# Eight x quarter slots, an earlier sum of squares and eight keys-only tiles first in an attention-plus-FFN layer

### What does this kernel compute?

```python
n = layernorm(x)
q = rope(rmsnorm(n @ Wq.T, q_norm_w)); k = rope(rmsnorm(n @ Wk.T, k_norm_w)); v = n @ Wv.T
att = 50 * tanh(q @ k.T / sqrt(128) / 50)          # causal mask, 4 query heads share a key head
x = x + softmax(att) @ v @ Wo.T + bo
h = layernorm(x)
w = top-2 expert weights of sigmoid(h @ W_router)
gate, up = h @ W_gate + lora(h, w), h @ W_up + lora(h, w)
hidden = silu(gate) * up
out = x + hidden @ W_down + lora(hidden, w)
```

### Which lines change?

Three things. During the projections x has eight quarter slots, the two new ones in a buffer `xe` that shares its place with buffers of the second pass; there the six slots of `xq` are used again, with semaphores of their own, and the stages that write over `xe` wait until the last quarter is normalised. The sum of squares of a unit is issued on VectorE ahead of its rotation, and the scaling on GpSimd one part earlier. `EARLY`, the number of keys-only tiles ahead of the first own tile, is 8; tiles 8 to 11 of the kind "o" then each stand before their "q" tile.

```diff
-EARLY = 12
+EARLY = 8
 LATE = 4
...
+        xe = sb(s1, "xe", [128, 2 * 512], F32)
...
-            if n >= 6:
-                e.wait_ge(nrm, n - 5)
-                if n - 6 >= 4 * NT:
-                    e.wait_ge(x1_st[n % 6], 16 * x1_count(n - 6))
-            e.dma_start(xq[:, (n % 6) * 512:(n % 6) * 512 + 512], src).then_inc(x_ld[n % 6], 16)
+            if n < 4 * NT:
+                if n >= 8:
+                    e.wait_ge(nrm, n - 7)
+                e.dma_start(xs(n), src).then_inc(x_ld[n % 8], 16)
+            else:
+                m = n - 4 * NT
+                if m >= 6:
+                    e.wait_ge(nrm, n - 5)
+                    e.wait_ge(x1_st[m % 6], 16 * x1_count(n - 6))
+                else:
+                    e.wait_ge(nrm, 4 * NT - 8 + m + 1)
+                e.dma_start(xs(n), src).then_inc(x2_ld[m % 6], 16)
+
+        def xs(n):
+            k = n % 8 if n < 4 * NT else (n - 4 * NT) % 6
+            return xq[:, k * 512:(k + 1) * 512] if k < 6 else xe[:, (k - 6) * 512:(k - 5) * 512]
...
-            for n in range(6, 9):
+            for n in range(4, 11):
                 x_load(e, n)
...
-                            for n in range(4 * i + 10, 4 * i + 13):
-                                x_load(e, n)
+                            for n in range(4 * i + 12, 4 * i + 15):
+                                if n < 4 * NT + 6:
+                                    x_load(e, n)
                 elif kind == "x" and it[2] == 0:
-                    x_load(e, 4 * it[1] + 9)
+                    if 4 * it[1] + 11 < 4 * NT + 6:
+                        x_load(e, 4 * it[1] + 11)
...
+                    e.wait_ge(nrm, 4 * NT)
...
-                if kind == "m" and it[2] == 2 and it[1] > 0 and UNITS[it[1] - 1][0] != "v":
+                if kind == "m" and it[2] == 1 and it[1] > 0 and UNITS[it[1] - 1][0] != "v":
                     rms_scale(e, it[1] - 1)
...
                     if part == 0 and u > 0 and UNITS[u - 1][0] != "v":
+                        mean_square(v, u - 1)
                         rope(v, u - 1)
-                    if part == 2 and u > 0 and UNITS[u - 1][0] != "v":
-                        mean_square(v, u - 1)
```

More of the change, by code:

```diff
@@ L417, in tr_f32 @@
             return pb[(2, 7)[tr_bank(k)]]
-        const_ld = S("const_ld"); idb_ld = S("idb_ld"); wr_ld = S("wr_ld"); x_ld = [S(f"x_ld{i}") for i in range(6)]
+        const_ld = S("const_ld"); idb_ld = S("idb_ld"); wr_ld = S("wr_ld"); x_ld = [S(f"x_ld{i}") for i in range(8)]; x2_ld = [S(f"x2_ld{i}") for i in range(6)]
         tab_ld = S("tab_ld"); tab_rd = S("tab_rd")
@@ L550, in sync_prog @@
                             ).then_inc(wr_ld, 16)
-            for n in range(4, 6):
-                x_load(e, n)
-            for n in range(6, 9):
+            for n in range(4, 11):
                 x_load(e, n)
@@ L625, in sync_prog @@
                     e.dma_start(x1d[j * 128:(j + 1) * 128, cb * 512:(cb + 1) * 512],
-                                xq[:, (n % 6) * 512:(n % 6) * 512 + 512]).then_inc(x1_st[n % 6], 16)
+                                xs(n)).then_inc(x1_st[(n - 4 * NT) % 6], 16)
                     if cb == 0 and j > 0:
@@ L643, in sync_prog @@
                     for k in range(6):
-                        e.wait_ge(x1_st[k], 16 * max(x1_count(n) for n in range(4 * NT, 4 * NT + 4 * NJ) if n % 6 == k))
+                        e.wait_ge(x1_st[k], 16 * max(x1_count(n) for n in range(4 * NT, 4 * NT + 4 * NJ) if (n - 4 * NT) % 6 == k))
                 e.wait_ge(ghd, 2 * NF * (b + 1))
@@ L740, in add_bias @@
             q = n % 4
-            e.wait_ge(x_ld[n % 6], 16 * (n // 6 + 1))
-            e.dma_start(xq[:, (n % 6) * 512:(n % 6) * 512 + 512],
+            e.wait_ge(x2_ld[(n - 4 * NT) % 6], 16 * x1_count(n))
+            e.dma_start(xs(n),
                         bo[None, q * 512:(q + 1) * 512].broadcast_to([128, 512]),
-                        accum_op=ALU.add).then_inc(xb[n % 6], 16)
+                        accum_op=ALU.add).then_inc(xb[(n - 4 * NT) % 6], 16)
         def scores(e, j):
@@ L932, in stats @@
             n = 4 * i + q
-            v.wait_ge(x_ld[n % 6], 16 * (n // 6 + 1))
-            vo(v.bn_stats(b6[:, 6 * q:6 * q + 6], xq[:, (n % 6) * 512:(n % 6) * 512 + 512]))
+            v.wait_ge(x_ld[n % 8], 16 * (n // 8 + 1))
+            vo(v.bn_stats(b6[:, 6 * q:6 * q + 6], xs(n)))
             if q == 3:
@@ L953, in normalise @@
                 v.tensor_scalar(xn[:, (n % 3) * 512:(n % 3) * 512 + 512],
-                                xq[:, (n % 6) * 512:(n % 6) * 512 + 512], m4[:, 0:1], m4[:, 3:4],
+                                xs(n), m4[:, 0:1], m4[:, 3:4],
                                 op0=ALU.subtract, op1=ALU.mult).then_inc(nrm, 1)
@@ L1041, in wo_add @@
             n = 4 * NT + 4 * j + cb
-            sl = xq[:, (n % 6) * 512:(n % 6) * 512 + 512]
+            sl = xs(n)
             v.wait_ge(ud, parts_done(u))
-            v.wait_ge(xb[n % 6], 16 * x1_count(n))
+            v.wait_ge(xb[(n - 4 * NT) % 6], 16 * x1_count(n))
             v.tensor_tensor(sl, pb[5 + u % 2][:, 0:512], sl, op=ALU.add).then_inc(wad, 1)
@@ L1210, in hidden @@
                 for k in range(6):
-                    v.wait_ge(x1_st[k], 16 * max(x1_count(i) for i in range(4 * NT, 4 * NT + 4 * NJ) if i % 6 == k))
+                    v.wait_ge(x1_st[k], 16 * max(x1_count(i) for i in range(4 * NT, 4 * NT + 4 * NJ) if (i - 4 * NT) % 6 == k))
             if b == 1 and sp == 0:
```

### Where does the old version spend its time?

One profiled execution on the slowest core, in us unless ns is written; L12 is line 12 of the kernel. 1 busy time (PEld: TensorE's weight loads), 2 busy tenths in 40 slices (PEclk: granted clock), 3 DMA queues, 4 the chain that ended last, 5 costly groups with the idle time before them and its releaser, 6 DMA issues.

```text
span 3609.0 us, 55938 instructions; the slowest of 8 cores (3593.6 to 3609.0 us)
## 1 busy us (share of the span) xinstructions
PE 3275.0 (91%) x19622; PEld 1621.6 (45%) x19622; DVE 1185.8 (33%) x2644; ACT 1251.6 (35%) x1429; POOL 577.4 (16%) x792
## 2 busy tenths in 40 slices
PE   4678889997899997768999999999989999999999
PEld 1334445554455553333444444454434444444444
DVE  3577666655455652113211111110011111111000
ACT  1115778887788998991000000000000000000000
POOL 2345444444212210001000000000000000000000
PEclk9899999999999999999999999999999999999999
DMA  7622211115645552016644443556474444444551
GB/s 149 144 77 74 70 56 54 52 52 112 136 117 127 138 129 54 29 36 123 123 77 79 80 76 73 91 113 131 128 126 75 75 75 77 79 77 97 119 118 60
DMA packets 136848, 331.77 MB, mean 92 GB/s; under 512 B 16760, under 2 KB 54584, under 8 KB 120448
## 3 DMA queue, kind: packets, MB, share of 16 engines
q0 software_dynamic: 34656, 180.38, 29.2%
q1 hardware_dynamic: 101920, 147.82, 13.8%
HBM read 436.90 MB, written 54.82 MB: 136 GB/s over the span
## 4 chain that ended last, share of the span: by engine, by line
PE 72%; issue 8%; DVE 7%; DMA 5%; ACT 5%; POOL 1%; DVEq 1%; SPq 0%; ACTq 0%; POOLq 0%
PE ps_u L1445 11%; PE ps_t L1421 8%; PE ps_v L1423 8%; PE ps_s L1421 8%; PE ps_s L1423 8%; PE ps_v L1445 6%; PE ps_u L1285 5%; PE ps_v L1328 5%; PE ps_s L1310 4%; PE ps_u L1376 4%; ACT eb L859 4%; DMA raw<-tabs 2%; DMA xq<-xw 2%; DVE xn L953 1%; DVE eb L1011 1%
## 5 line engine op out<-in xcount | busy, mean ns | idle before, releaser
L850 ACT ACTIVATE th<-ps_s 128x1024 f32<-128x1024 f32 x544 | 557.4, 1025 | 232.7 <-PE ps_s L1310 207.1
L859 ACT ACTIVATE eb<-th 128x1024 bf16<-128x1024 f32 x544 | 571.1, 1050 | 1.3 <-PE ps_v L1328 1.3
L1285 PE MATMUL ps_u<-wreg,lnT 128*128 128x512 bf16 x2048 | 544.5, 391 | 6.2 <-DVE tb L978 4.4
L1421 PE MATMUL ps_s<-wreg 128*128 128x512 bf16 x1376 | 523.2, 380 | 10.4 <-DVE hT L1217 10.4
L1423 PE MATMUL ps_s<-wreg 128*128 128x512 bf16 x1376 | 523.0, 380 | 0.0
L1421 PE MATMUL ps_t<-wreg 128*128 128x512 bf16 x1376 | 522.9, 380 | 0.0
L1423 PE MATMUL ps_v<-wreg 128*128 128x512 bf16 x1376 | 522.6, 380 | 0.0
L1328 PE MATMUL ps_v<-vv,eb 128*128 128x129 bf16 x4352 | 342.6, 223 | 108.6 <-DVE eb L1011 73.8
L1445 PE MATMUL ps_u<-wreg,hT 128*128 128x512 bf16 x1806 | 398.3, 380 | 3.0 <-DVE hT L1217 2.8
L1328 PEld LDWEIGHTS ps_v<-vv,eb 128*128 128x128 bf16 x4352 | 281.3, 99 | 262.4 <-issue 207.1
L1310 PE MATMUL ps_s<-qa,kf 128*128 128x512 bf16 x1088 | 330.5, 386 | 62.8 <-ACT th L850 56.7
(11 more groups left out here) (127 smaller groups left out, 2870.0 us busy)
## 6 DMA issues: line engine op xcount, KB each, us to landing
wreg<-wgu POOLq DMA_DIRECT2D x86, 1088.0 KB, 10.3
xq<-xw SPq DMA_DIRECT2D x192, 256.0 KB, 4.1
wreg<-wd POOLq DMA_DIRECT2D x40, 1024.0 KB, 17.7
xq<-bo POOLq DMA_DIRECT2D x64, 256.0 KB, 6.7
x1d<-xq SPq DMA_DIRECT2D x64, 256.0 KB, 3.0
io<-x1d SPq DMA_DIRECT2D x64, 256.0 KB, 3.4
out<-io SPq DMA_DIRECT2D x64, 256.0 KB, 2.9
wreg<-wq POOLq DMA_DIRECT2D x16, 512.0 KB, 7.5
```

The lines of the kernel that those rows point to most:

```text
L850: a.activation(th_of(n), ps_s[:, :], ACT.Tanh, scale=1.0 / KSCALE).then_inc(td, 1)
L859: a.activation(eb[:, (m % NE) * 1024:(m % NE) * 1024 + 1024], th_of(m), ACT.Exp, scale=50.0).then_inc(ed, 1)
L1285: ins = t.matmul(pb[5 + u % 2][:, 0:512], lnT[:, sl + a * 128:sl + (a + 1) * 128], wreg[:, base + cc * 512:base + (cc + 1) * 512], start=( ...
L1421: t.matmul(pb[2 * sp][:, 0:512], page(pg, cc * 128, (cc + 1) * 128), mv3, start=(cc == 0), stop=False)
```

### How fast was the old version?

| what | value |
|---|---|
| timed runs | median 3728.12 us (3655.35 to 4137.94, 3 runs) |
| profiled execution | 3610.51 us, span of the slowest core 3609.0 us |
| spans of the 8 cores | 3593.6 to 3609.0 us |
| granted clock of the 8 cores | 0.981 to 0.985 |
| busy: PE, ACT, DVE, POOL | 3275.0 (91%), 1251.6 (35%), 1185.8 (33%), 577.4 (16%) us |

### What was expected?

TensorE was taken to wait for x in the head and ScalarE in the tail, and to be the limit in the middle. 22 + 28 + 25 = 75 us off 3655 us gave 3580 us, range 3510 to 3665 us.

### What happened to the run time?

The kernel needs nearly the same time, 0.45% less.

The changed kernel takes 3599.23 us (median of 10 runs, 3596.81 to 3603.91); the kernel before, run beside it ten times, 3616.99 us. The ratio is 0.9955 with a 95% interval of 0.9935 to 0.9975: faster by 0.45%, about 16 us, where 75 us were forecast. The forecast started from 3655 us, the quickest of three runs; the seven later runs of the kernel before took 3607.7 to 3620.48 us. All ratios are to the kernel before on the same chip, and they leave out executions in which cores ran at a visibly lower granted clock and took longer.

What follows compares the result with a forecast made beforehand.

Steps and rivals of the forecast that it cites:

- The forecast start of attention: Head: attention starts about 60 us sooner than the first value matmul's 258.8 us; only part reaches the tail.
- Eight slots hide the latency of the loads of x: Head: quarters are asked for half a tile sooner; a third of the 67 us wait goes, 22 us.
- Four moved keys-only tiles lose 7 us of idle time each: Head: tiles of 16 us with 9 us of PE work move beside attention and lose idle time, 28 us.
- The tail gives back 25 of the 87 us: Tail, 1300 to 1600 us: the sooner attention start takes 25 us from PE's 87 us of idle time.
- The strongest other side: Head: moved tiles swap idle time for later stalls; nothing gained, 20 us lost, 3675 us; no separate chance given.
- The earlier sum of squares gives nothing: Head, up to 260 us: frees ScalarE's 14.2 us wait, mostly off the path; 0 to 5 us, none counted.

Runs made afterwards that it cites:

- before: The kernel without the change, run beside the changed one ten times: 3616.99 us.
- after: The changed kernel (eight slots, earlier sum of squares, EARLY = 8) against the kernel before: 3599.23 us, ratio 0.9955.

### Why was the prediction wrong?

The direction was right, the size was not: 75 us were forecast (2%), 16 us came (ratio 0.9955, 0.9935 to 0.9975). That the time forecast, 3580 us, lies only 19 us from the measured 3599 is luck: it was counted down from 3655 us, and the kernel before took 3608 to 3620 us in its seven later runs. The forecast start of attention, about 60 us sooner, was right (58 us on the slowest core); what the kernel makes of it was not.

**The main cause.** The change starts attention 55 us sooner, but the program order hands it to ScalarE at the old rate: about 16 pairs for each own tile (a tile with queries), 14 for each tile of the second pass (the Wo projection). ScalarE's idle time ahead of the tanh grew from 232.7 to 287.6 us, by just the lead. Only 22 of 544 pairs left the last stretch before the FFN, in which TensorE has little but attention to do and ScalarE sets the pace at 2.08 us a pair (tanh 1025 ns, exp 1052 ns). With the changed kernel's order made denser and nothing else changed (39 pairs more ahead of that stretch) the kernel took 0.9845 of the time before: another 40 us. Not all of that is density. The denser order also moved the masks of the pairs clear of a chain of small operations on VectorE; that collision, told below, is worth 12 us when it alone is removed (0.9922), which leaves 28 us for the pairs. With the denser order and twelve keys-only tiles first, so that attention starts 36 us later, the kernel took 0.9947. Against the same kernels with twelve tiles first, eight are worth 0.24% with the order that the change had, 0.57% with that order and no collision, and 1.0% with the denser order. So an earlier start pays more when the order uses it; how much of the last step is still the placing of masks was not separated.

**Eight slots hide the latency of the loads of x, 22 us.** Too much. With the slots and the earlier sum of squares, and twelve keys-only tiles first as before, the kernel took 0.9979 of the time before, 7.6 us less. The trace of that kernel shows the first exp 17 us sooner. Up to 260 us VectorE's wait for x shrank from 67.7 to 36.4 us, but its wait for GpSimd's 1/std grew from 24.9 to 38.4, GpSimd's for the rotary tables from 20.0 to 38.1, and TensorE's wait for normalised quarters went only from 67.0 to 64.3 us. Of the 67 us, 42 are two single waits ahead of 55 us, at the very start, and the slots left these as they were (44 us). The term was read off the first wait of a chain; the next one took over. In the chain of waits of the first 200 us the loads of the rotary tables have 32% before and 32% with the whole change: GpSimd prepares the tables, and 1/std stands behind that in its queue. Whether an earlier table load frees the head was not tried.

**Four moved keys-only tiles lose 7 us of idle time each, 28 us.** The time of such a tile was estimated at 16 us, 9 of them work. The trace of the kernel before has the four from 159 to 211 us, 13 us each, with 13 us of idle TensorE in them together. So about 13 us at most were to be had. With eight keys-only tiles first as the only change, the kernel took 0.9982 of the time before, 6.5 us less.

**The tail gives back 25 of the 87 us that TensorE idles between 1300 and 1600 us.** Here the failing step was that a gain in the tail was counted and its price was not. The stretch from the end of second-pass tile 11 to the FFN did get shorter, from 348 to 304 us, more than was forecast. But the end of tile 11 itself came 32 us later than before: it now has 22 pairs more in front of it, and 17.8 us of new waits. A pair moved ahead saves 2.08 us of ScalarE's time in the tail and costs the stretch ahead 1.1 us (43 us for the 39 pairs of the denser order), or 1.6 us where the denser order had twelve keys-only tiles first (56 us for 35 pairs). And nothing reached the last two tiles with attention beside them, 254 us against 256: their 109 pairs (110 before) wait for ScalarE with hardly any other work of TensorE left, wherever attention began.

**The strongest other side: idle time in the head is swapped for later stalls.** It was named, with a loss of 20 us as its outcome. A later stall did come, but not where it was expected (the rotation and scaling of the own tiles, SyncE's waits for a slot), and it did not take the whole gain. In five tiles of the second pass the mask that opens a group of pairs fell behind the chain of router weights on VectorE, 17.8 us of new wait for TensorE. With the chain moved one part later (a part is a quarter of a projection unit) in those tiles alone the kernel took 0.9922, 12 us less than the changed kernel. This is an accident of the order that moved with `EARLY`, not a cost of starting sooner.

**The earlier sum of squares gives nothing.** ScalarE's wait for it did vanish (14.2 us up to 260 us), and it was not tried apart from the slots.

The tile order alone and the slots with the sum alone gave 6.5 and 7.6 us; together these are 14 of the 16 us.

### What carries over to other kernels?

When work of a slower engine is interleaved in a fixed order, ask how many of its items the order leaves for the stretch with no filler, and count each item moved ahead at both prices: what it saves there and what it costs where it lands. After any change of order, look at each in-order engine for a long chain of small operations that now stands in front of something the busiest engine waits for; if the items repeat with the tile's period, so does the collision. A wait is a link of a chain: before its whole length is booked as a gain, find the link that would end last without it. And count a forecast time down from a start that enough runs support.

### What did the runs show of the hardware?

The forecast had no term for the granted clock. In the profiles of all kernels but one its records show two levels, 1 (2.4 GHz) and 0.5 (1.2 GHz), and it is low where TensorE had been waiting: 0.87 before and 0.91 after between 50 and 200 us, where TensorE waits for normalised x, and 1.00 before in tiles 7 to 11 of the second pass, where TensorE is 99% busy, against 0.98 with the mask waits. Over the program, before had 126 us at the half level, after 150, the kernel with the slots and the sum alone 109, and the one with the router chain behind the mask in all tiles 169, with the worst ratio of all (0.9996). The Trainium skill, "TensorE: Matmul & The Clock Gate", section "Terms", puts the penalty at the throttled time times (1 - K/N), which is half of it here; by that, an estimate, the 24 us more at half clock cost after 12 us. No run changed the clock alone, and the times do not follow it: the kernel with the least time at half clock, 109 us, is slower than after. So this cost stays an estimate.

The Trainium skill, "TensorE: Matmul & The Clock Gate", section "Part 1: The HAM clock gate", tells of a peak-current limiter that takes a whole die to 13/16 of the clock once three of its cores run dense matmuls. In seven of the eight profiles no core has a record at that level, though all eight cores run the FFN from 1700 us on; the granted clock in that stretch on the slowest core of after is 1.00:

```profile
1700.00:3596.00 1896.00, 1874.97 (x9276) 860.40 (x9273) 287.82 (x472) 100.92 (x170) 71.70 (x133) 1.00 0.47 93
```

The one profile of the kernel with the chain moved in five tiles has records at 0.8125, which is 13/16, on every core, 1159 to 1345 us each. The level agrees with the page, the extent does not: no whole die was at it at once. Cores 2, 3, 6 and 7 have these records between 48 and 1448 us, cores 0, 1, 4 and 5 only from 2541 us on. What sets it off no run here shows.
